# Two middle batches of a fused adaLN layer: a loop on the engines, or written out

## The diff under test

The loop over batches 1 and 2 is replaced on all five engines by a loop of the program that writes the kernel, so that the instructions of batch 1 stand once and those of batch 2 behind them, with constants in place of register values. The helper `alone`, which stood between waits on register values and the instruction behind them and raised a semaphore that nobody reads, goes with all its calls. The order of work of each engine, the tiles, the buffers and the semaphores' meanings stay.

```diff
-        waited = sem("waited")
...
-        def alone(eng):
-
-
-            eng.sem_inc(waited, 1)
-
...
                 elif name == "maxT":
                     pe.wait_ge(max_split, GROUPS * ph.b + k + 2)
-                    alone(pe)
...
             pe.wait_ge(w_split, 6)
             pe.wait_ge(rest_in, 48)
-            with pe.Fori(1, BATCH - 1) as b:
+            for b in range(1, BATCH - 1):
                 steps(mid(b), True)
             steps(last, True)
...
-            with act.Fori(1, BATCH - 1) as b:
+            for b in range(1, BATCH - 1):
                 steps(mid(b), True)
...
-            with dve.Fori(1, BATCH - 1) as b:
+            for b in range(1, BATCH - 1):
                 steps(mid(b))
...
-            with pool.Fori(1, BATCH - 1) as b:
+            for b in range(1, BATCH - 1):
                 steps(mid(b))
...
                 wait_past(sp, scoresT_full, 4 * KT * (GROUPS * ph.b + hp))
-                alone(sp)
...
-            with sp.Fori(1, BATCH - 1) as b:
+            for b in range(1, BATCH - 1):
                 steps(mid(b))
```

More of the change, by code:

```diff
@@ L634, in evacuate @@
                         t, shift, scale = (ph.b + 1, SA, CA) if name == "hT" else (ph.b - 1, SB, CB)
-                        alone(act)
                         run(whole[:, k % 2, :], src, ACT.Identity, bias=modT[:, shift, dt, bass.ds(t, 1)],
@@ L740, in norm_moments @@
                 dve.wait_ge(stats_ready[which], 2 * n + th + 1)
-                alone(dve)
                 for t in range(4 * th, 4 * th + 4):
@@ L1008, in split @@
                 wait_past(pool, parts_out[n % 2], 16 * (4 * (ph.b + 1) + n // 2))
-                alone(pool)
                 src, hi, lo = whole[:, n % 2, :], parts[:, n % 2, 0, :], parts[:, n % 2, 1, :]
```

## The computation

```python
h = _layernorm(x, axis=-1) * (1 + ca) + sa
x = x + ga * _L0_attn_ref(h, Wq, bq, Wk, bk, Wv, bv, Wo, bo)   # 16 heads, softmax over 1024 keys
h = _layernorm(x, axis=-1) * (1 + cb) + sb
x = x + gb * _L0_ffn_ref(h, wf, uf, bf, wi, ui, bi, wc, uc, bc, wo, uo, bo, in_c)
...
def step(c, xt):                                   # in _L0_ffn_ref, scanned over the batches
    ft = jax.nn.sigmoid(xt @ wf.T + c @ uf.T + bf)
    it = jax.nn.sigmoid(xt @ wi.T + c @ ui.T + bi)
    gt = jnp.tanh(xt @ wc.T + c @ uc.T + bc)
    c = ft * c + it * gt
```

## Where the time went without the edit

| | before |
|---|---|
| median of 3 runs | 1151.57 us (1141.23, 1151.57, 1154.61) |
| the profiled execution | 1154.1 us, span 1152.2 us |
| mean granted clock of TensorE | 0.946 |
| TensorE (PE) busy | 1053.1 us, 91% |
| VectorE (DVE) busy | 881.5 us, 77% |
| ScalarE (ACT) busy | 655.5 us, 57% |
| GpSimd (POOL) busy | 285.6 us, 25% |
| instructions fetched by queues q8 and q14 | 1.32 MB |

### Profiler output for the unedited kernel

The page is one execution under the profiler, slowest core; times in us unless marked ns, Lnnn a source line. Parts: engine busy times, 40 slices in busy tenths (PEclk is TensorE's granted clock), DMA queues, the critical chain, the costliest instruction groups (busy, mean ns, idle before and its releaser), DMA issues.

```text
span 1152.2 us, 19700 instructions
## 1 busy us (share of the span) xinstructions
PE 1053.1 (91%) x5888; PEld 531.1 (46%) x5888; DVE 881.5 (77%) x1649; ACT 655.5 (57%) x1226; POOL 285.6 (25%) x224
## 2 busy tenths in 40 slices
PE   1798999999998999999799999999999999997793
PEld 1654344533344444555334445555444334554682
DVE  8669797888898988776569988776788997412557
ACT  0211587677774777665455776655666777565131
POOL 7276023100042341110223441110231002103226
PEclk9975799999998999999869999999999999999797
DMA  5364013211310241111301241111211110004005
GB/s 214 92 154 86 27 31 120 85 53 36 107 42 22 88 135 48 53 53 51 105 7 29 85 139 48 53 52 53 71 29 35 60 30 2 19 20 165 36 1 201
DMA packets 58157, 78.83 MB, mean 68 GB/s; under 512 B 20801, under 2 KB 39105, under 8 KB 57025
## 3 DMA queue, kind: packets, MB, share of 16 engines
q1 hardware_dynamic: 57856, 77.11, 21.8%
q10 hardware_dynamic: 192, 0.39, 0.2%
HBM read 44.97 MB, written 27.26 MB: 63 GB/s over the span
## 4 chain that ended last, share of the span: by engine, by line
PE 81%; DVE 11%; issue 3%; ACT 2%; POOL 1%; POOLq 0%; DMA 0%; DVEq 0%; ACTq 0%
PE acc L428 22%; PE scoresT L409 20%; PE scores L395 12%; PE aux L442 5%; DVE max_half L706 4%; PE aux L444 4%; PE aux L443 4%; ACT probs L605 2%; PE aux L452 2%; PE aux L461 2%; DVE xn L752 2%; PE aux L486 2%; PE aux L454 1%; PE aux L453 1%; PE scoresT L442 1%
## 5 line engine op out<-in xcount | busy, mean ns | idle before, releaser
L706 DVE TENSOR_REDUCE max_half<-scores 128x1 f32<-128x512 f32 x1024 | 644.6, 684 | 153.0 <-PE scores L395 151.2
L605 ACT ACTIVATE probs<-scoresT 128x512 f32<-128x512 f32 x1024 | 550.9, 597 | 247.4 <-PE scoresT L409 246.5
L395 PE MATMUL scores<-stack 48*128 48x512 f32 x1024 | 293.9, 451 | 18.0 <-DVE max_half L706 17.0
L409 PE MATMUL scoresT<-stack 51*128 51x512 f32 x1024 | 290.9, 504 | 15.2 <-ACT probs L605 9.0
L428 PE MATMUL acc<-probs,v_now 128*32 128x512 f32 x2048 | 283.1, 625 | 2.4 <-ACT probs L605 1.2
L409 PEld LDWEIGHTS scoresT<-stack 51*128 51x128 f32 x1024 | 114.3, 188 | 307.0 <-ACT probs L605 243.4
L395 PEld LDWEIGHTS scores<-stack 48*128 48x128 f32 x1024 | 150.4, 197 | 73.5 <-DVE max_half L706 64.6
L428 PEld LDWEIGHTS acc<-probs,v_now 128*32 128x32 f32 x2048 | 41.3, 109 | 79.5 <-issue 73.3
L658 ACT ACTIVATE gates<-aux,cols 128x512 f32<-128x512 f32 x35 | 24.1, 689 | 75.7 <-PE aux L444 75.7
L1021 POOL TENSOR_SCALAR f_hi<-whole 128x512 fp32r<-128x512 f32 x36 | 22.4, 623 | 175.2 <-ACT whole L636 118.7
L442 PE MATMUL aux<-f_hi,w_hi 128*128 128x512 f32 x122 | 53.9, 442 | 1.4 <-POOL cell_lo L1038 1.4
(11 more groups left out here) (191 smaller groups left out, 1136.9 us busy)
## 6 DMA issues: line engine op xcount, KB each, us to landing
stack<-halves SPq DMA_DIRECT2D x378, 64.0 KB, 2.7
halves<-parts SPq DMA_DIRECT2D x32, 512.0 KB, 2.8
xn<-in_x SPq DMA_DIRECT2D x4, 1024.0 KB, 6.1
x<-in_x SPq DMA_DIRECT2D x4, 1024.0 KB, 6.7
x_spill<-x SPq DMA_DIRECT2D x3, 1024.0 KB, 3.9
pre_spill<-attn SPq DMA_DIRECT2D x12, 256.0 KB, 2.0
stack<-pre_spill SPq DMA_DIRECT2D x3, 1024.0 KB, 6.8
probs<-x_spill SPq DMA_DIRECT2D x12, 256.0 KB, 6.2
```

The costliest lines, as they stand in the source:

```text
L395: mm(scores[m % BANKS][:, :], q_of(slot, h)[0:STACK, kt * P:(kt + 1) * P], k_of(slot, h)[0:STACK, kh * HALF:(kh + 1) * HALF], start=True, ...
L409: mm(scoresT[m % BANKS][:, :], k_of(slot, h)[0:ROWS, kt * P:(kt + 1) * P], q_of(slot, h)[0:ROWS, qh * HALF:(qh + 1) * HALF], start=True, s ...
L605: run(probs[:, i % 2, h, qh * HALF:(qh + 1) * HALF], scoresT[m % BANKS], ACT.Exp).then_inc(exp_done, 1)
L706: v.tensor_reduce(max_half[:, hp % 2, col:col + 1], scores[m % BANKS][:, :], AX.X, ALU.max).then_inc(scores_used, 1)
```

## Expected

The prediction took TensorE, busy all but a few per cent of batches 1 and 2, as the bound; 5.8 + 4.8, about 10.6 us, off 1151.6 gave 1141 us, between 1132 and 1149.

## On the chip

Slower: a run takes 1.2% more time than it did.

| | before | after |
|---|---|---|
| first measurement, median | 1148.96 us (4 runs, 1141.23 to 1154.61) | 1163.01 us (4 runs, 1157.06 to 1163.70) |
| ratio to before | | 1.0117, interval 1.0067 to 1.0167 |
| second measurement, in a later job, median | 1157.56 us (21 runs) | 1154.39 us (11 runs, 1144.86 to 1164.91) |
| ratio to before | | 1.0001, interval 0.9954 to 1.0049 |
| profiled execution (first measurement) | 1154.1 us, span 1152.2 | 1163.7 us, span 1161.9 |

The first measurement says 1.2% slower, the second, with the same program, no difference. Three of the first four runs had a clock of 0.934; the eleven later ones spread from 0.932 to 0.957.

The account below looks back on a forecast made before the run.

Parts of the forecast that it names:

- The jump's idle time of 5.8 us goes.: Crossing from batch 1 to batch 2: straight code removes TensorE's 5.78 us idle time at the jump back, 5.5 to 5.8 us.
- The low clock behind the jump, 4.8 us, goes with it.: Start of batch 2: the 1.2 GHz clock behind the stall, priced at 4.8 us against batch 1, should stay up.
- model of a cheap crossing: Start of batch 3, out of the loop: waits of only 0.17 and 0.72 us; batch 1 to 2 should cross likewise.
- The increments give little.: Register arithmetic and increments of `alone`: little gain, as a step without dense work takes 2.95 us in batches 0 and 2.
- The rival that the prediction priced at 1158 us: Longer code fetched again, engines stalling in several places, clock falling at each: about 1158 us; slower by over 1%: 0.07.

## Afterwards

### Why the prediction was wrong

The forecast was 10.6 us faster, and the change brought none of that. Runs are compared below "at the same clock": a line of time against a run's mean granted clock, 6.7 us for each 0.01, is taken out. The main cause: the jump's 5.8 us were gained, and GpSimd holding VectorE up took them back, in two kinds of places that the change itself creates: a cast that takes 4.32 us instead of 0.17 at the start of batch 2, and a subtraction that takes 1.03 us instead of 0.18 once in each of batches 1 and 2. The 1.2% slower of the first measurement, beyond that, goes with a lower mean clock in its four runs (0.934 in three of them), and a second measurement of eleven runs did not show it.

1. **"The jump's idle time of 5.8 us goes."** Right. TensorE stood idle for 5.78 us at the end of the loop body before, and crosses with waits of 0.17 and 0.72 us after. With the loop alone written out and every increment kept, the kernel took 1141.9 us, 0.9936 of before (0.9894 to 0.9977). That this is the 1141 us of the forecast is luck: at the same clock the gain was 3.1 us (give or take 1.3) and not 10.6.

2. **"The low clock behind the jump, 4.8 us, goes with it."** This step failed. It was read from one execution, by comparing batch 2 with batch 1. Taking the jump out did not keep the clock up: in all four written-out variants, and in both executions of the kernel after, it fell to 1.2 GHz near the start of batch 2, for 13.7 to 27.3 us, and the first sixteen steps took 63.3 to 71.6 us where 57.3 to 57.6 is usual with a high clock (before: 66.1). In three of them it fell within 0.7 us of the batch's first exponential, before any long cast. Nor does a jump always bring the price: of three traces with the loop, two had some 23 us of low clock behind it, and the third, in which only the residual addition was cut into slices, was back at 2.4 GHz within 4 us of starting again after 5.42 us of idle time. The size was off as well: batch 1, with which batch 2 was compared, had a low stretch of its own of 6.8 us. What makes the clock fall at a crossing with waits of only 0.17 and 0.72 us stays open.

3. **What the prediction did not look for: what ran beneath the stall.** While TensorE and VectorE stood still at the jump, GpSimd and the load that it waits for went on. So the addition of the bias to the residual (GpSimd, 4.53 us) began 0.4 us before TensorE started again and was over 1.4 us before VectorE came to its cast:

```profile
573.05 4.53 POOL L1064 TENSOR_TENSOR x<-x,ga_bo 128x2048 f32<-128x2048 f32 x1 [1.86 <-DMA x<-in_x]
...
579.03 0.17 DVE L720 CAST max_parts<-neg_max 128x16 bf16<-128x16 f32 x1
```

Take the stall away and the two meet: the cast takes 4.32 us instead of 0.17, and TensorE waits 3.24 us. The row was there to be read: at the start of batch 3, which the prediction took as its model of a cheap crossing, the same pair collided before the change too, and TensorE waited 2.19 us:

```profile
831.79 4.54 POOL L1064 TENSOR_TENSOR x<-x,ga_bo 128x2048 f32<-128x2048 f32 x1
...
833.09 3.28 DVE L720 CAST max_parts<-neg_max 128x16 bf16<-128x16 f32 x1
```

What the collision costs depends on the clock that it meets: about 4 us in the three executions where the clock was still high, and about 1 us in the two where it had already fallen (estimates from the times of the first sixteen steps, with 0.4 us taken off for each microsecond of low clock). In those three the clock fell within 1.1 us of the end of TensorE's wait; that the wait brought it down was not shown, as it fell without a wait in others. Cut into eight slices, the addition left a cast of 0.62 us and no wait of TensorE above 0.8. By time alone that was not clear of noise: about 1.9 us at the same clock against the written-out kernel without slices, give or take some 2.5, across two jobs. The Trainium skill (SBUF — State Buffer, "SBUF: two separate sides") says that VectorE and GpSimd contend for a shared pair of ports, "an exclusive lock, not a bandwidth split", and that whichever starts first has it for the whole instruction. The trace agrees: the cast ended 0.03 us behind the 4.52 us addition, and with slices each of the two small operations waited for about one slice.

4. **"The increments give little."** The sign was wrong. They were thought to be pure overhead; on GpSimd they were a delay of a tenth of a microsecond in the right place. Without them the halving of the cell starts 0.03 us ahead of VectorE's subtraction and holds it for 1.03 us in place of 0.18, in batches 1 and 2 alike. Putting back GpSimd's increments alone, and none of the other four engines', made the kernel 5.4 us faster at the same clock, give or take 2.3. The traces show about 3 us of it: batch 1, with the clock high throughout, took 246.1 us with GpSimd's increments and 247.6 without any, 0.9 us of this in the pair of heads with the halving, and batch 2 holds the same work. That the rest comes from the increments is not shown. The cast at the start of batch 2 was shorter with them (2.73 us in place of 3.92 and 4.32), but that goes with a clock that had already fallen there; without any increments VectorE came as late, once the clock had fallen.

5. **The sum.** From the rows of after, as an estimate: 5.8 us gained at the jump, about 4 lost at the start of batch 2 and 0.9 at each of two halvings, which leaves nothing. The runs agree: the kernel after stands 0.8 us above before at the same clock (give or take 2.2), and the second measurement gives 1.0001 directly. With every increment kept, and so no hold at the halvings, it was 3.1 us less than before (give or take 1.3). The rival that the prediction priced at 1158 us, more code to fetch and stalls in several places, is not what happened, though its time came nearer than the forecast: the kernel after fetched less, 1.04 MB against 1.32, and TensorE's idle time put down to issue was at most 0.2 us at the crossing.

6. **The 14 us between the first medians.** In the two profiled executions, batch 0 accounts for 11.4 us: the low clock at the beginning lasted 92.2 us in place of 58.0, while the matmuls up to 129 us were the same ones within 0.3 us. In another execution of the same kernel it lasted 78.5 us, and over 11 runs its mean clock was that of before. The range of the prediction, 17 us wide, was too narrow for medians of three or four runs: 21 runs of before in one job went from 1144 to 1169 us. The clock seems not to be all chance, though: behind TensorE's 1.5 us wait, where the halving of the cell held VectorE up, it fell for 3.4 us in five of eight cases, and in none of the ten halvings without a hold. A comparison at the same clock leaves that part of the holds' price out. The Trainium skill (TensorE: Matmul & The Clock Gate, "What's actually happening") says that the window of the clock gate is free-running, so that the same kernel's change of clock falls differently from run to run, by ±500 ns. The 92.2 and 78.5 us of one program agree with that in kind and not in size: 14 us between two executions are not explained by it.

What stays open: whether the increments of the other engines shorten the low stretch at the beginning. In the single traces it lasted 44.4 to 58.0 us in the four kernels that keep them in prologue and batch 0 and 64.9 to 92.2 us in the five executions without, but over the runs of one chip the mean clock does not show it (0.945 and 0.947 without them, 0.947 for before). What ended the low clock was not tried by itself. Not tried either was the obvious cure, GpSimd's increments kept and the addition in slices.

### What to carry to other kernels

Before taking out a stall, list what the other engines go on with during it, and where their work will fall against the engine that stood still. A long GpSimd instruction on SBUF tensors can hold up small VectorE casts and two-input operations that it meets, as here; slicing it bounded each hold to about one slice, for a total of 5.53 us in place of 4.52. A semaphore instruction that nobody needs can be what keeps two engines in a good order; take such instructions out one engine at a time, and not together with a change of structure. And where the granted clock moves a kernel by 1 or 2% from run to run, compare many runs, also at equal mean clock, before a difference of 1% is explained; but look in the traces for falls of the clock that stand right behind a wait, as those may be the kernel's own.

### What the hardware showed that was not expected

- Jumping back to the head of a long loop body left TensorE idle for 5.78, 5.42 and 5.55 us in three kernels, and VectorE for 4.54, 4.91 and 3.85 us; falling out of the loop left no such gap.
- One long GpSimd instruction stretched small VectorE operations that met it: a cast of 0.17 us to 2.73 to 4.32 us, a subtraction of 0.18 us to 4.38 us, each ending within 0.1 us of it. In the same execution the reductions from PSUM kept their mean of 683 ns.
- An order settled by 0.03 us was repeated in every trace: with GpSimd's increment its halving started 0.20 us behind what it waits for and VectorE's subtraction was ahead, without it 0.09 us behind, and the subtraction was held.
- Written out, the program fetched less by its instruction queues although two batches stand in it as code of their own: 1.04 MB against 1.32, and 1.06 MB with every increment kept.
- A low clock lasted 44 to 92 us at the beginning of kernels whose matmuls from 93 us on were the same, with TensorE busy in 36.3 of 37 us before it rose in one and stayed low in the other.
- Time went with a run's mean granted clock by 6.7 us for each 0.01, by one line for the kernels of a job, in both jobs; it left a spread of 1.7 us in one and 2.5 us in the other.
